# Attention's results kept transposed, with the sums inverted by way of DRAM

**Trace summary.** One profiled execution on the slowest core, in us unless ns is written; L12 is line 12 of the kernel. 1 busy time (PEld: TensorE's weight loads), 2 busy tenths in 40 slices (PEclk: granted clock), 3 DMA queues, 4 the chain that ended last, 5 costly groups with the idle time before them and its releaser, 6 DMA issues. The chain is left out here.

```text
span 2737.9 us, 55078 instructions
## 1 busy us (share of the span) xinstructions
PE 2483.5 (91%) x20166; PEld 1505.1 (55%) x20166; DVE 1931.8 (71%) x3187; ACT 1577.5 (58%) x3345; POOL 481.7 (18%) x541
## 2 busy tenths in 40 slices
PE   6886999999999999999999999776999988998896
PEld 6774444444444444444444444475787877877675
DVE  8776888888888888888888886344533644644547
ACT  4431677777777777777777777432244433432442
POOL 2002001010101010101010101312232432423414
PEclk9996899999999999999999999775999999999999
DMA  7999665665656565656565650331143422422533
GB/s 258 393 367 258 89 102 81 98 78 85 87 84 81 91 81 90 81 82 88 83 82 89 82 89 14 125 116 60 35 123 120 118 78 64 120 73 67 151 105 100
DMA packets 164962, 305.70 MB, mean 112 GB/s; under 512 B 45607, under 2 KB 112334, under 8 KB 156366
## 3 DMA queue, kind: packets, MB, share of 16 engines
q1 hardware_dynamic: 151358, 265.56, 46.7%
q0 software_dynamic: 12288, 33.57, 4.0%
q10 hardware_dynamic: 1072, 3.23, 0.4%
HBM read 165.13 MB, written 127.68 MB: 107 GB/s over the span
## 5 line engine op out<-in xcount | busy, mean ns | idle before, releaser
L804 ACT ACTIVATE at_P<-at_ST 128x512 f32<-128x512 f32 (+4 forms) x2176 | 1096.0, 559 | 375.0 <-PE at_ST L847 352.9
L755 DVE TENSOR_REDUCE f_part<-at_R 128x2 f32<-128x804 f32 x1024 | 976.1, 994 | 122.4 <-PE at_R L835 116.5
L862 PE MATMUL at_OP<-at_P,at_V 128*32 128x256 f32 x8192 | 643.1, 385 | 16.0 <-ACT at_O L812 12.9
L847 PE MATMUL at_ST<-at_Q,at_K 64*128 64x512 f32 (+4 forms) x1428 | 344.0, 455 | 3.5 <-ACT at_P L804 3.5
L862 PEld LDWEIGHTS at_OP<-at_P,at_V 128*32 128x32 f32 x8192 | 163.4, 108 | 264.6 <-ACT at_P L804 185.1
L835 PE MATMUL at_R<-at_K,at_Q 64*128 64x402 f32 x1344 | 271.3, 392 | 5.1 <-DVE f_part L755 5.1
L738 POOL TENSOR_SCALAR_AFFINE_SELECT at_P<-at_P 128x512 f32<-128x512 f32 x128 | 81.6, 637 | 1092.5 <-ACT at_P L804 1092.5
L847 PEld LDWEIGHTS at_ST<-at_Q,at_K 64*128 64x128 f32 (+1 forms) x1428 | 141.7, 180 | 219.0 <-ACT at_P L804 204.0
L752 DVE TENSOR_REDUCE f_mx<-at_R 128x2 f32<-128x256 f32 (+3 forms) x256 | 209.9, 821 | 42.9 <-PE at_R L828 40.8
L1768 DVE TENSOR_TENSOR ex_ab<-ex_bank,ex_sg 128x256 f32<-128x256 f32 x148 | 62.8, 424 | 231.3 <-ACT ex_sg L1851 175.8
L835 PEld LDWEIGHTS at_R<-at_K,at_Q 64*128 64x128 f32 x1344 | 128.1, 185 | 115.8 <-issue 69.2
(11 more groups left out here) (240 smaller groups left out, 4234.8 us busy)
## 6 DMA issues: line engine op xcount, KB each, us to landing
at_K<-k_parts SPq DMA_DIRECT2D x126, 264.1 KB, 9.0
k_parts<-pj_kpart SPq DMA_DIRECT2D x32, 800.5 KB, 8.8
ex_xb<-sorted SPq DMA_DIRECT2D x148, 128.0 KB
expert_rows<-ex_rb SPq DMA_DIRECT2D x148, 128.0 KB
v_items<-pj_vbuf SPq DMA_DIRECT2D x32, 544.0 KB, 8.0
q_parts<-pj_qpart SPq DMA_DIRECT2D x32, 512.0 KB, 10.3
at_Q<-q_parts SPq DMA_DIRECT2D x252, 64.0 KB, 9.3
f_K<-k_parts SPq DMA_DIRECT2D x60, 264.1 KB, 9.8
```

Of the source, the lines that this page charges most:

```text
L755: dve.tensor_reduce(part[:, :, p, q, c], buf[:, :, 0:XC], AX.X, ALU.max).then_inc(s_drain, 1)
L804: act.activation(Pt[(NKT * n + s) % NP][0:rows, h, c0:T], ST[(NST * n + s * G + h) % NB][0:rows, c0:T], ACT.Exp, scale=SCALE).then_inc(s_e ...
L847: pe.matmul(ST[t % NB][0:rows, c0:T], K[n % NU][half, p, keys], Q[n % NU][half, kind, p, c0:T], start=True, stop=True).then_inc(s_st, 1)
L862: ins = pe.matmul(OP[32 * h:32 * h + 2 * D, at], V[n % 2][0:rows, key_tile(s), h, :], Pt[(NKT * n + s) % NP][0:rows, h, at], start=s in (0 ...
```

**Timings so far.**

| | us |
|---|---|
| median of 3 runs | 2745.57 |
| the profiled execution | 2740.03 |
| its span in the trace | 2737.9 |
| PE busy in the span | 2483.5 (91%) |
| DVE busy | 1931.8 (71%) |
| ACT busy | 1577.5 (58%) |
| POOL busy | 481.7 (18%) |
| attention, 300 to 1735: PE busy of 1435 | 1396.87 |
| the same: DVE, ACT, POOL busy | 1209.33, 1110.88, 135.30 |
| the same: DMA engines' mean share | 0.57 |
| mix, 1748 to 1905: PE busy of 157, granted clock | 112.57, 0.66 |

**Computes.**

```python
att = jnp.einsum('bhqd,bhkd->bhqk', q, k) * scale          # causal mask on att
y = jnp.einsum('bhqk,bhkd->bhqd', jax.nn.softmax(att, axis=-1), v)
attc = jnp.einsum('bhqd,bhkd->bhqk', qc, kc) * scale
y = y + jnp.einsum('bhqk,bhkd->bhqd', jax.nn.softmax(attc, axis=-1), vc)
y = y.transpose(0, 2, 1, 3).reshape(x.shape[0], T, C)
x = x + jnp.tanh(g_xattn[0]) * (y @ Wp + bp)
...
x = x + jnp.tanh(g_ffn[0]) * _L0_ffn_ref(_layernorm(x), ...)   # two layers of top-2 of 6 experts
```

**Patch.** O stays transposed and keeps self and cross side by side. GpSimd copies one row of sums of each head to 32 partitions (DC); VectorE inverts them all at once (`RCP`, at the fourth tile of the next item); GpSimd writes the inverses to DRAM (RC), loads them back spread over each head's 32 rows (RD), multiplies and adds, and the item is stored as 128 rows of 512 columns (YT). SyncE's loads for item n + 2, which started when item n - 1 had released its buffers, now also wait until RD is there (`s_rm`), and come after the self shift rows in its order. The last item has a chain of its own. The mix stage loads YT straight into the projection's layout, without transposes, converts a batch by one instruction for each of ACT and DVE, has two banks `xt` instead of one, and loads Wp, y and the first expert's weights ahead of the small biases.

```diff
+                    if (s, half) == (3, 0) and n:
+                        ev.append(("RCP", n - 1))
-                    if (s, half) == (1, 0) and n:
-                        ev.append(("OUT", n - 1, SELF))
-                    if (s, half) == (CTXT + 1, 0):
-                        ev.append(("OUT", n, CROSS))
...
                 for n in range(NI):
+                    shift_rows(n, SELF)
+                    if n >= 1:
+                        sp.wait_ge(s_rm, 32 * n)
                     if n + 2 < NI:
                         load(n + 2)
                         load_values(n + 2)
                     clear(n)
+                    if n >= 1:
+                        store(n - 1)
                     if n % NG == 1:
...
-                    shift_rows(n, SELF)
-                    if n >= 1:
-                        store(n - 1)
                     if n + 1 < NI:
                         shift_rows(n + 1, CROSS)
...
+                def sums(n):
+                    pool.wait_ge(s_oe, 2 * (n + 1))
+                    if n >= 1:
+                        pool.wait_ge(s_ri, n)
+                    for h in range(G):
+                        pool.dma_start(DC[32 * h:32 * h + 32, :], O[32 * h + D:32 * h + D + 1, :, :]).then_inc(s_dc, 16)
+                def output(n):
+                    pool.wait_ge(s_ri, n + 1)
+                    pool.dma_start(RC[n], RI[:, :]).then_inc(s_rm, 16)
+                    pool.wait_ge(s_rm, 32 * n + 16)
+                    pool.dma_start(RD[:, :, :], RC[n].rearrange("(h o j) c -> h o (j c)", h=G, o=1).to_broadcast([G, 32, 2 * T])
+                                   ).then_inc(s_rm, 16)
+                    pool.wait_ge(s_rm, 32 * n + 32)
+                    pool.tensor_tensor(yk[:, :, :], O[:, :, :], RD[:, :, :], ALU.mult).then_inc(s_ym, 1)
+                    pool.wait_ge(s_ym, n + 1)
+                    if n >= 2:
+                        pool.wait_ge(s_yst[n % 2], 16 * (n // 2))
+                    pool.tensor_tensor(yT[n % 2][:, :], yk[:, 0, :], yk[:, 1, :], ALU.add).then_inc(s_ya, 1)
...
+                def invert(n):
+                    dve.wait_ge(s_dc, 16 * G * (n + 1))
+                    if n >= 1:
+                        dve.wait_ge(s_rm, 32 * n - 16)
+                    dve.reciprocal(RI[:, :], DC[:, :]).then_inc(s_ri, 1)
...
-                        pe.wait_ge(s_oe, 2 * n + (1 if e[2] == CROSS else 2))
-                        for q in range(QT):
-                            ins = pe.transpose(buf[:, 0, q * P:(q + 1) * P], O[e[2]][:, q * P:(q + 1) * P], idf[:, :])
...
-                    if e[0] == "A":
-                        b = e[1]
-                        pe.wait_ge(s_y[b % 2], 16 * (b // 2 + 1))
-                        if b:
-                            pe.wait_ge(s_yL, KC * b)
-                        for c in range(KC):
-                            for t in range(QT):
-                                ins = pe.transpose(tp[:, c, t * P:(t + 1) * P], y[b % 2][:, t, c * P:(c + 1) * P], idf[:, :])
-                        ins.then_inc(s_T, 1)
```

More of the change, by code:

```diff
@@ L522, in _, with stage_attend @@
                 body(B - 1, False)
-def stage_attend(nc, a, QS, KS, VS, YS, XS, XR, idf, idm, mqm, first):
+def stage_attend(nc, a, QS, KS, VS, YT, RC, XS, XR, idf, idm, mqm, first):
     with ExitStack() as ctx:
@@ L542, in stage_attend @@
         sh = [r_.sb(f"sh{k}", [G * QT, 2, P], F32R) for k in range(2)]
[L543 to L546, removed]
+        O = r_.sb("O", [P, 2, T])
+        DC, RD = r_.sb("DC", [P, 32]), r_.sb("RD", [P, 2, T])
+        RI = r_.sb("RI", [P, 32])
+        yk, yT = r_.sb("yk", [P, 2, T]), [r_.sb(f"yT{u}", [P, T]) for u in range(2)]
         ST = [r_.ps(f"ST{i}", [P, T]) for i in range(NB)]
@@ L555, in stage_attend @@
         s_xs, s_xr, s_one = r_.sem("xs"), r_.sem("xr"), r_.sem("one")
-        (s_v, s_st, s_ex, s_msk, s_av, s_fill, s_drain, s_oe, s_ya, s_pm, s_sr, s_rc) = (
-            r_.sem(n) for n in ("v", "st", "ex", "msk", "av", "fill", "drain", "oe", "ya", "pm", "sr", "rc"))
+        (s_v, s_st, s_ex, s_msk, s_av, s_fill, s_drain, s_oe, s_ya, s_pm, s_sr, s_ri) = (
+            r_.sem(n) for n in ("v", "st", "ex", "msk", "av", "fill", "drain", "oe", "ya", "pm", "sr", "ri"))
+        s_dc, s_rm, s_ym, s_last = (r_.sem(n) for n in ("dc", "rm", "ym", "last"))
         SELF, CROSS = 0, 1
@@ L624, in stage_attend @@
             events += item_events(n)
-        events += [("AV", NI - 1, LAST, halves(LAST)[-1]), ("OUT", NI - 1, SELF)]
+        events += [("AV", NI - 1, LAST, halves(LAST)[-1]), ("RCP", NI - 1)]
         av_done = {}
@@ L629, in stage_attend @@
                 av_done["all"] = av_done[e[1:3]] = av_done.get("all", 0) + 1
-        slot = {e: k for k, e in enumerate(x for x in events if x[0] in ("MAX", "SHIFT", "OUT"))}
+        slot = {e: k for k, e in enumerate(x for x in events if x[0] in ("MAX", "SHIFT"))}
         with nc.Block() as block:
@@ L668, in store @@
                     sp.wait_ge(s_ya, n + 1)
-                    sp.dma_start(YS[n // NG, :, :, n % NG * GC:(n % NG + 1) * GC], ysum[n % 2][:, :, :]).then_inc(s_yst[n % 2], 16)
+                    sp.dma_start(YT[n], yT[n % 2][:, :]).then_inc(s_yst[n % 2], 16)
                 for n in WRITES:
@@ L692, in _ @@
                                      ).then_inc(s_xr, 16)
-                    shift_rows(n, SELF)
-                    if n >= 1:
-                        store(n - 1)
                     if n + 1 < NI:
                         shift_rows(n + 1, CROSS)
-                store(NI - 1)
+                sp.wait_ge(s_ym, NI - 1)
+                for kind in (CROSS, SELF):
+                    sp.wait_ge(s_oe, 2 * NI - kind)
+                    for h in range(G):
+                        sp.dma_start(RD[32 * h:32 * h + D, kind, :], O[32 * h + D:32 * h + 2 * D, kind, :]).then_inc(s_last, 16)
+                    sp.wait_ge(s_last, 16 * G * (2 - kind))
+                sp.wait_ge(s_ri, NI + 4)
+                sp.dma_start(YT[NI - 1], yT[(NI - 1) % 2][:, :]).then_inc(s_yst[(NI - 1) % 2], 16)
                 for u in range(2):
@@ L730, in _ @@
                 ones(2)
+                def sums(n):
+                    pool.wait_ge(s_oe, 2 * (n + 1))
+                    if n >= 1:
+                        pool.wait_ge(s_ri, n)
+                    for h in range(G):
+                        pool.dma_start(DC[32 * h:32 * h + 32, :], O[32 * h + D:32 * h + D + 1, :, :]).then_inc(s_dc, 16)
[11 more added lines that the diff above has]
+                    pool.tensor_tensor(yT[n % 2][:, :], yk[:, 0, :], yk[:, 1, :], ALU.add).then_inc(s_ya, 1)
                 for n in range(NI):
+                    if n >= 1:
+                        sums(n - 1)
                     if n + 1 < NI:
                         values(n + 1)
+                    if n >= 1:
+                        output(n - 1)
                     for s in range(CTXT, NKT):
@@ L739, in _ @@
                                            pattern=[[0, G], [1, P]], channel_multiplier=-1).then_inc(s_msk, 1)
[L740 to L745, removed]
             @block.vector
@@ L772, in shift_parts, with last_output @@
                                              ).then_inc(s_drain, 1)
[L774 to L777, removed]
+                def invert(n):
+                    dve.wait_ge(s_dc, 16 * G * (n + 1))
                     if n >= 1:
[L779 to L783, removed]
-                for e in events:
+                        dve.wait_ge(s_rm, 32 * n - 16)
+                    dve.reciprocal(RI[:, :], DC[:, :]).then_inc(s_ri, 1)
+                def last_output():
+                    for i, kind in enumerate((CROSS, SELF)):
+                        dve.wait_ge(s_last, 16 * G * (i + 1))
+                        dve.reciprocal(RD[:, kind, :], RD[:, kind, :]).then_inc(s_ri, 1)
+                        dve.wait_ge(s_ri, NI + 2 * i)
+                        dve.tensor_tensor(yk[:, kind, :], O[:, kind, :], RD[:, kind, :], ALU.mult).then_inc(s_ri, 1)
+                    dve.wait_ge(s_ri, NI + 3)
+                    dve.wait_ge(s_ya, NI - 1)
+                    dve.wait_ge(s_yst[(NI - 1) % 2], 16 * ((NI - 1) // 2))
+                    dve.tensor_tensor(yT[(NI - 1) % 2][:, :], yk[:, 0, :], yk[:, 1, :], ALU.add).then_inc(s_ri, 1)
+                for e in events:
+                    if e[0] == "RCP":
+                        if e[1] < NI - 1:
+                            invert(e[1])
+                        else:
+                            last_output()
                     if e not in slot:
@@ L791, in _ @@
                         reduce_tile(n, e[2], k, R[k % 2])
-                    elif e[0] == "SHIFT":
+                    else:
                         shift_parts(n, e[2], k, R[k % 2])
-                    else:
-                        output(n, e[2], R[k % 2])
             @block.scalar
@@ L811, in _ @@
                         act.wait_ge(s_av, av_done[e[1:3]])
```

(85 more changed lines are left out.)

**Outcome.** The kernel now needs 11.0% more time.

The kernel became slower: 3050.58 us (median of 8 runs, 3039.46 to 3060.1) against 2746.76 us, a ratio of 1.110, 95% interval 1.1075 to 1.1124. The forecast was 2860 us.

A forecast was written before the change was run, and what follows sets the result against it. TensorE was taken to pace attention and stop for shift rows behind late loads: about 4.2 us for each of 31 items, 130 us, less some 16 us of projection, giving 2860 us, 2700 to 2955 in 8 of 10 cases.

The forecast's parts named there:

- TensorE sets the pace: Attention before the change: TensorE is busy for almost the whole of an item, whose period is 45.5 us.
- the transposes are worth about 1.7 us an item: Attention: eight transposes an item leave TensorE, 1.3 us, with the waits around them perhaps 1.7 us.
- The loads fill the queue for 28.5 us: SyncE's queue in attention: loads and the store behind them, worked in order, keep it full 28.5 us after the first load.
- the next shift rows land behind them: Attention: the next item's cross shift rows queue behind the loads, landing at 49 to 52 us, wanted at 43 to 45.
- The start of the loads: Attention: reciprocal about 13.7 us into the item, then two transfers of 6 to 8 us together; loads start at 20 to 22.
- The clock: Attention: the prediction has no term for a slower TensorE clock after a stop.
- The forecast's 4.2 us an item: Attention: period of 49.5 us instead of 45.5, counted as about 4.2 us for each of 31 items, 130 us.
- Up to 16 us come off the projection: Projection: eight transposes a batch go, 1.97 us each batch, 16 us in all at most.
- The strongest way to the other side: Attention: rows overtake loads or queue empties faster, waits stay hidden, transposes come off: 2675 us; faster by over 0.3% got 0.25.

**Why the prediction had the direction and missed the size.**

The main cause: the change sends the sums of each item through three rounds of transfers (4 x 4 KB out, 16 KB to DRAM, 512 KB back), one after the other, in a stage whose loads keep the transfer engines full for some 26 us of a 45 us item, and a small transfer needs about 12 us instead of 1.6 among those loads. The change lets the chain go first and holds the loads back; then the next item's shift rows meet the loads, and TensorE stands 241.9 us for them. With those transfers left out and the loads first, the kernel took 2699.81 us; with the transfers and the loads first 2935.33; as the change has it, 3050.58.

How full the transfer engines are, from the trace of the kernel before, 1002 to 1050 in 40 slices of 1.2 us (each digit is the busy share in tenths; 21 slices stand at 8 or 9):

```profile
DMA  0000000009998999998998999999994000000000
```

The sum closes. Between the run without the transfers (period 43.76 us) and the change (54.88 us) lie 31 x 11.12 = 345 us. TensorE's 29 stops for the shift rows are 241.9 us; the same 13.8 thousand matmuls of attention are busy 1450.25 - 1352.14 = 98 us longer, since the stops are followed by some 7 us at half clock. Together that is 340 us.

- TensorE sets the pace, and the transposes are worth about 1.7 us an item: right, a little high. Without the chain's transfers the period fell from 45.24 to 43.76 us, 1.5 us an item.
- The loads fill the queue for 28.5 us, and the next shift rows land behind them: the time was right, 28.8 us (1085.33 to 1114.14), but that is no proof of the reason given. That the rows stand in order behind the loads in one queue was wrong for the most part: moved to another engine's queue they still took 11.8 us, and TensorE still stood 184.4 us for them.
- The start of the loads, put at 20 to 22 us into the item, was mis-sized. It was 27.4 us in the item that starts at 1057.97. The two transfers behind the reciprocal took 11.4 us (1073.93 to 1085.33), not 6 to 8, because the 512 KB one needs 7.9 us; the prediction had taken a 512 KB load of another shape for its price. Split into four transfers of 32 rows, each lands in 2.8 us, and that alone took the kernel to 2927.29 us. And the reciprocal ended 16.0 us into the item, not 13.7, because TensorE restarts at half clock: in item 1 of the same trace, ahead of which TensorE does not stop, it ended 13.3 us behind the first scores.

```profile
328.87 0.64 PE L889 MATMUL at_ST<-at_Q,at_K 64*128 64x512 f32 x2
...
341.84 0.34 DVE L809 RECIPROCAL at_RI<-at_DC 128x32 f32<-128x32 f32 x1
```

- The clock was put at nothing: 98 us of the 345 us. A stop was priced at its own length; here each cost 3.4 us of slow matmuls on top of its 8.3 us. That price did not shrink with the stop: with the 512 KB in four transfers, 27 stops of 3.8 us each were left, and the matmuls were still busy 1456.12 - 1352.14 = 104 us longer, 3.9 us a stop.
- The forecast's 4.2 us an item (its own 49.5 - 45.5 gives 4.0, 124 us and not 130) holds a stop of about 5.9 us less the 1.7 us of the transposes. With the shift rows landing at 49 to 52 us and wanted at 43 to 45, as it had them, it would have allowed a stop of 4 to 9 us. Measured were 9.64 us an item: 241.9 / 31 = 7.8 of stops, 98 / 31 = 3.2 of slow matmuls, less 1.5.
- Up to 16 us come off the projection: they did not. The stage went from 166.1 to 165.2 us, and the last item's chain put 7.1 us ahead of it. TensorE was busy less in the stage (97.24 us from 2046 to 2212, against 115.07 from 1741 to 1908), but started 13.7 us behind the stage's first load instead of 4.1, as it waited for the first expert's weights; what else holds the stage's length is not shown.
- The strongest way to the other side, in which the rows overtake the loads or the queue empties faster: neither came. Its time, 2675 us, was near what the kernel takes without the chain's transfers, 2699.81 us; the projection that gives nothing and a slightly smaller gain per item make up most of the difference.

**What to carry to other kernels.**

Before a small result is sent through DRAM to change its layout, look at what the transfer engines do at that moment: each small transfer on the way costs its latency under load (about 12 us here), not the 1.6 us of idle engines, and moving the large loads out of its way here only handed the delay to the next small transfer. Eight transposes that cost TensorE 1.5 us an item were cheaper than any of the five arrangements of these transfers that were measured (2927 to 3122 us, against 2746.76). And where TensorE stops once per item, add the slow restart to the price of the stop: 3.4 to 3.9 us here, for a stop of 8.3 us as for one of 3.8.

**What the runs showed of the hardware.**

- The shape of a transfer decided its speed. The 512 KB from DRAM to RD, in four groups of rows, took 7.9 us at a mean DMA share of 0.21; the same bytes as four transfers of 32 rows took 2.8 us each, and 5.2 us from the first issue to their use instead of 9.1. The Trainium skill, page "DMA: Bandwidth & Descriptors", section "Why a DMA increments its semaphore by 16 and not by 1", says that a transfer is spread over the largest number of engines up to 16 that divides the slowest dimension (other than 1) of both sides. With a slowest dimension of four that would be 4 of 16 engines, and the trace agrees: 0.21 of the engines' time in that stretch, against 1.03 under the loads.
- A second queue is no second road. 4 KB took 1.6 us on GpSimd's queue with the loads held back, 12.6 us (the sums) and 11.8 us (the shift rows) with them running on SyncE's, and the 512 KB 30.3 us instead of 7.9. The same page of the Trainium skill, section "Queues, rings and completion order", says that each transfer engine takes its queues in turn, packet by packet. The measurement bounds what that was worth here: the rows' own queue took TensorE's waits from 241.9 to 184.4 us, no further.
- The granted clock was 0.50 (1.2 GHz) in the last 8 us of a stop of 11.0 us and stayed there for the next 7 us of dense matmuls; over the next 9 us it was 0.90.
